# The router of both attentions: four batches at once, weights stationary in four column groups, logits turned back

### What does this kernel compute?

```python
# x: (16 batches, 112 tokens, 256); 8 experts in both layers
x = x + tanh(g_xattn[0]) * xattn0(layernorm(x), ctx, mask, ...)
xn = layernorm(x)
scores = xn @ router_DE                      # (16*112, 256) @ (256, 8), layer 0
x = x + tanh(g_ffn[0]) * moe0(xn, top1 of scores, shared expert)
x = x + tanh(g_xattn[1]) * xattn1(layernorm(x), ctx, ...)
xn = layernorm(x)
logits = (xn @ Wr) / sqrt(256)               # (16*112, 256) @ (256, 8), layer 1
x = x + tanh(g_ffn[1]) * moe1(xn, top2 of logits + rb, shared expert)
```

### Which lines change?

The router ran once for each batch, with the 112 tokens as stationary weights and the 8 router columns moving. Now it runs once for four batches, in the passes 8, 12, 16 and 20 of each attention. The stationary weights are the router's: both layers' 8 columns padded with zeros to 32, in one of the four column groups of the array for each batch, and the batch's 112 tokens move. The result is the turned logits, 128 partitions (4 batches of 32) by 112 tokens. ACT copies them to SBUF after `pT`, PE turns them by one 128x112 transpose (into a free part of bank 5, or of bank 3 for the last group), and ACT writes the logits after the query. PE's transpose stands in its stream after the transposes of the probabilities and ahead of the next pass. Both layers' router weights now share one tile, cleared by GpSimd before the loads.

```diff
@@ -214,7 +214,7 @@
         exp_first = f.take(1)
         bqbk = f.take(KD)
         gates_raw, tanh_g = f.take(4), f.take(4)
-        route_w = [f.take(KD, E), f.take(KD, E)]
+        route_w = f.take(KD, P // GT)
         rb_bc = f.take(E)
         logits = f.take(NB, E)
         mv = f.take(2, 6, 2)
@@ -267,6 +267,7 @@
             if l.n == 0:
                 a.cross = ar.take(2, D)
             a.xn = ar.take(2, D)
+            a.logitsT = ar.take(T)
             k = Arena((KT, 0, 1792))
             if l.n == 0:
                 a.Aqk, a.Wv, a.gp, a.bp, a.vbias = k.take(KD, D), k.take(KD, D), k.take(D), k.take(D), k.take(D)
@@ -321,8 +322,10 @@
             a.final_read = both_layers("a_final_read", l, NB)
             a.xn_ready = both_layers("a_xn_ready", l, NB)
             a.xnturn_done = both_layers("a_xnturn_done", l, NB)
-            a.router_done = both_layers("a_router_done", l, NB)
-            a.logits_ready = both_layers("a_logits_ready", l, NB)
+            a.router_done = both_layers("a_router_done", l, NB // GT)
+            a.logitsT_ready = both_layers("a_logitsT_ready", l, NB // GT)
+            a.logits_turned = both_layers("a_logits_turned", l, NB // GT)
+            a.logits_ready = both_layers("a_logits_ready", l, NB // GT)
             a.xnT_ready = both_layers("a_xnT_ready", l, NB)
             a.rstd_ready = both_layers("a_rstd_ready", l, NB + 7)
             a.mask_in0 = both_layers("a_mask_in0", l, 8 * NB)
@@ -469,6 +472,12 @@
         bias_own = sem("bias_own")
         dve_last = sem("dve_last")
 
+        def turned_logits(b):
+
+            if b < NB - 1:
+                return ps[0:T, 5, SJ * T:SJ * T + P]
+            return ps[0:T, 3, 264 + T:264 + T + P]
+
         def load_expert(eng, l, e4, s):
 
             g_w, u_w, b_w = expert_w[l.n]
@@ -788,10 +797,9 @@
                         nc.scalar.copy(a.pT[0:SR], ps[0:SR, 5, 0:SJ * T].rearrange("p (j t) -> p j t", j=SJ)
                                        ).then_inc(a.pT_ready.sem, 1)
                     b = i - 5
-                    if has(b):
-                        act.wait_ge(a.router_done.sem, a.router_done.at(b + 1))
-                        nc.scalar.activation(tile_of(logits, b), ps[0:T, 3, 264:264 + E], ACT.Copy,
-                                             scale=1.0 if l.n == 0 else SCALE).then_inc(a.logits_ready.sem, 1)
+                    if has(b) and b % GT == GT - 1:
+                        act.wait_ge(a.router_done.sem, a.router_done.at(b // GT + 1))
+                        nc.scalar.copy(a.logitsT, ps[:, 3, 264:264 + T]).then_inc(a.logitsT_ready.sem, 1)
                     b, v = i + 2, (u + 2) % 4
                     if has(b):
                         act.wait_ge(a.q_done.sem, a.q_done.at(b + 1))
@@ -805,6 +813,12 @@
                             ins = nc.scalar.activation(cq[0:T, v:v + 1], ps[0:T, 3, 256:257], ACT.Identity,
                                                        bias=c0[0:T])
                         ins.then_inc(a.q_ready.sem, 1)
+                    b = i - 5
+                    if has(b) and b % GT == GT - 1:
+                        act.wait_ge(a.logits_turned.sem, a.logits_turned.at(b // GT + 1))
+                        turned = turned_logits(b).rearrange("p (b c) -> p b c", b=GT)
+                        nc.scalar.activation(logits[0:T, b + 1 - GT:b + 1], turned[:, :, l.n * E:(l.n + 1) * E], ACT.Copy,
+                                             scale=1.0 if l.n == 0 else SCALE).then_inc(a.logits_ready.sem, 1)
                 loop(body)
 
             def first_chunk(l, c):
@@ -1096,13 +1110,16 @@
                     if due(upto(i + 2, NB)):
                         pe.wait_ge(a.q_ready.sem, a.q_ready.at(upto(i + 2, NB)))
 
-                    if isinstance(i, int) and due(upto(b, NB)):
-                        pe.wait_ge(a.logits_ready.sem, a.logits_ready.at(upto(b, NB)))
-                    if has(b):
+                    if has(b) and b % GT == GT - 1:
                         pe.wait_ge(a.xnT_ready.sem, a.xnT_ready.at(b + 1))
+                        if due(b // GT):
+                            pe.wait_ge(a.logits_ready.sem, a.logits_ready.at(b // GT))
+                        w = P // GT
                         for k in range(KD):
-                            ins = mm(ps[0:T, 3, 264:264 + E], xnT[:, k, b * T:(b + 1) * T], route_w[l.n][:, k], start=(k == 0),
-                                     stop=(k == KD - 1))
+                            for j in range(GT):
+                                ins = mm(ps[j * w:(j + 1) * w, 3, 264:264 + T], route_w[:, k],
+                                         xnT[:, k, (b + 1 - GT + j) * T:(b + 2 - GT + j) * T], start=(k == 0),
+                                         stop=(k == KD - 1))
                         ins.then_inc(a.router_done.sem, 1)
                     b = i + 2
                     if has(b):
@@ -1133,10 +1150,16 @@
                         pe.wait_ge(a.probs_ready.sem, a.probs_ready.at(b + 1))
                         if due(b):
                             pe.wait_ge(a.pT_ready.sem, a.pT_ready.at(b))
+                        if due(upto(b - 5, NB) // GT):
+                            pe.wait_ge(a.logits_ready.sem, a.logits_ready.at((b - 5) // GT))
                         for j in range(SJ):
                             ins = nc.tensor.transpose(ps[0:SR, 5, j * T:(j + 1) * T],
                                                       a.probs[0:T, j * SR:(j + 1) * SR], ident[0:T, 0:T])
                         ins.then_inc(a.pT_done.sem, 1)
+                    b = i - 5
+                    if has(b) and b % GT == GT - 1:
+                        pe.wait_ge(a.logitsT_ready.sem, a.logitsT_ready.at(b // GT + 1))
+                        nc.tensor.transpose(turned_logits(b), a.logitsT, ident).then_inc(a.logits_turned.sem, 1)
                 loop(body)
 
             def first_chunk(l, c):
@@ -2019,6 +2042,8 @@
             pool.wait_ge(ident_ready, 4)
             g_.affine_select(out=before, in_=ones_b, compare_op=ALU.is_gt, fill=0.0, base=0, pattern=[[1, T]],
                              channel_multiplier=-1).then_inc(ident_ready, 1)
+            pool.wait_ge(ident_ready, 5)
+            g_.memset(route_w, 0.0).then_inc(ident_ready, 1)
 
             a = A[0]
             pool.dma_start(a.Wv, Wv.rearrange("(k p) e -> p k e", p=P)).then_inc(wv_in, 16)
@@ -2028,8 +2053,9 @@
             pool.dma_start(a.gp, ln_p_g.partition_broadcast(P)).then_inc(small_in, 16)
             pool.dma_start(a.bp, ln_p_b.partition_broadcast(P)).then_inc(small_in, 16)
             pool.dma_start(a.vbias, bv.partition_broadcast(P)).then_inc(small_in, 16)
+            pool.wait_ge(ident_ready, 6)
             for n in range(2):
-                pool.dma_start(route_w[n], router_w[n].rearrange("(k p) e -> p k e", p=P)).then_inc(small_in, 16)
+                pool.dma_start(route_w[:, :, n * E:(n + 1) * E], router_w[n].rearrange("(k p) e -> p k e", p=P)).then_inc(small_in, 16)
             pool.dma_start(rb_bc, rb.partition_broadcast(P)).then_inc(small_in, 16)
             pool.dma_start(b1_c, w1_b.rearrange("(k p) -> p k", p=P), allow_slow_non_contiguous=True
                            ).then_inc(small_in, 16)
```

More of the change, by code:

```diff
@@ L497, in attention_left @@
             eng.wait_ge(a.final_read.sem, a.final_read.at(NB))
-            eng.wait_ge(a.logits_ready.sem, a.logits_ready.at(NB))
+            eng.wait_ge(a.logits_ready.sem, a.logits_ready.at(NB // GT))
             eng.wait_ge(a.xnT_ready.sem, a.xnT_ready.at(NB))
@@ L1234, in shared @@
                     back(l, 0, c)
-                pe.wait_ge(a.logits_ready.sem, a.logits_ready.at(NB))
+                pe.wait_ge(a.logits_ready.sem, a.logits_ready.at(NB // GT))
                 pe.wait_ge(a.xnT_ready.sem, a.xnT_ready.at(NB))
```

### What does the profiler show before the change?

One profiled execution on the slowest core, in us unless ns is written; L12 is line 12 of the kernel. 1 busy time (PEld: TensorE's weight loads), 2 busy tenths in 40 slices (PEclk: granted clock), 3 DMA queues, 4 the chain that ended last, 5 costly groups with the idle time before them and its releaser, 6 DMA issues.

```text
span 794.8 us, 17816 instructions
## 1 busy us (share of the span) xinstructions
PE 767.0 (97%) x5566; PEld 488.6 (61%) x5566; DVE 512.0 (64%) x1543; ACT 371.4 (47%) x753; POOL 203.8 (26%) x371
## 2 busy tenths in 40 slices
PE   7999999999999999999999999999899999999986
PEld 6788887656655555555678888765534444444444
DVE  4689876472265555553376666659667877787747
ACT  2778875331121221221154555533257777777730
POOL 5433333411112222211011011023213344333310
PEclk9899999999999999999999999999999999999999
DMA  7577678300400010111375673400001111111117
GB/s 195 130 215 211 192 197 308 126 0 0 131 21 28 27 42 27 31 32 32 113 216 163 212 249 116 158 24 1 26 15 49 42 42 48 49 42 42 41 50 250
DMA packets 50774, 77.38 MB, mean 97 GB/s; under 512 B 7830, under 2 KB 33948, under 8 KB 50684
## 3 DMA queue, kind: packets, MB, share of 16 engines
q1 hardware_dynamic: 25936, 37.91, 16.4%
q10 hardware_dynamic: 19612, 24.92, 9.8%
q0 software_dynamic: 5136, 13.41, 5.7%
HBM read 64.39 MB, written 11.83 MB: 96 GB/s over the span
## 4 chain that ended last, share of the span: by engine, by line
PE 80%; DVE 7%; issue 2%; DMA 2%; ACT 1%; POOL 1%; SPq 1%; DVEq 0%; ACTq 0%; POOLq 0%
PE ps L1345 25%; PE ps L1375 12%; PE ps L1197 7%; PE ps L1227 7%; PE ps L1087 4%; PE ps L1387 4%; PE ps L1034 4%; PE ps L1078 3%; PE ps L1157 3%; PE ps L1124 3%; PE ps L1118 2%; PE ps L1065 2%; PE ps L1291 1%; PE ps L1137 1%; PE ps L1104 1%
## 5 line engine op out<-in xcount | busy, mean ns | idle before, releaser
L2136 POOL DMA_INDIRECT returned<-work,ints x48 | 58.3, 1215 | 236.9 <-DVE work L1944 153.7
L1345 PE MATMUL ps<-expert_weights,work 128*32 x720 | 109.0, 595 | 1.6 <-issue 0.7
L1345 PE MATMUL ps<-work 128*32 128x512 f32 x240 | 108.6, 595 | 0.0
L1375 PE MATMUL ps<-expert_weights,work 128*32 (+1 forms) x456 | 106.3, 379 | 2.0 <-ACT xn_turned L896 2.0
L1904 DVE COPY expert_weights<-expert_weights 128x1024 f32 x120 | 81.0, 693 | 41.7 <-PE ps L1345 35.3
L1375 PE MATMUL ps<-work 128*32 128x256 f32 (+1 forms) x624 | 90.9, 379 | 0.0
L1345 PE MATMUL ps<-expert_weights,layer_constants 128*64 x288 | 89.0, 462 | 0.4 <-issue 0.4
L1375 PEld LDWEIGHTS ps<-expert_weights,work 128*32 128x32 f32 (+1 forms) x456 | 55.8, 123 | 53.3 <-issue 25.0
L932 ACT COPY work<-ps 128x512 f32<-128x512 f32 x48 | 28.2, 587 | 115.4 <-PE ps L1387 115.4
L1375 PE MATMUL ps<-xn_turned,work 128*32 128x256 f32 (+1 forms) x312 | 75.2, 379 | 0.0
L1345 PE MATMUL ps<-xn_turned,layer_constants 128*64 128x352 f32 x216 | 73.6, 463 | 0.0
(11 more groups left out here) (341 smaller groups left out, 1740.5 us busy)
## 6 DMA issues: line engine op xcount, KB each, us to landing
expert_weights<-in_L_ffn_W_dram ACTq DMA_DIRECT2D x24, 512.0 KB, 6.1
work<-in_ctx_dram SPq DMA_DIRECT2D x32, 336.0 KB
expert_weights<-in_L_ffn_w_eDF_dram ACTq DMA_DIRECT2D x8, 704.0 KB, 5.2
expert_weights<-in_L_ffn_w_eDF_dram SPq DMA_DIRECT2D x8, 704.0 KB, 9.4
xn_rows<-expert_weights ACTq DMA_DIRECT2D x32, 112.0 KB, 3.5
work<-returned SPq DMA_DIRECT2D x16, 224.0 KB, 4.6
expert_weights<-mask_rows SPq DMA_DIRECT2D x16, 164.1 KB, 4.3
expert_weights<-in_L_ffn_w_eFD_dram ACTq DMA_DIRECT2D x4, 640.0 KB, 9.3
```

The source lines that it names most:

```text
L1345: ins = mm(ps[lo:hi, 2 * half + h, 0:l.FH], m.gT[:, u % 2, k, lo:hi], w, start=(k == 0), stop=(k == KD - 1))
L1375: ins = mm(ps[lo:hi, 7, 0:D], m.midT[:, c, lo:hi], w, start=(c == 0), stop=(c == l.FC - 1))
L2136: g_.indirect_dma_start(out=yg[l.n][:, :], out_offset=bass.IndirectOffsetOnAxis(ap=slot_dest[:, i:i + 1], axis=0), in_=m.yo[:, i % 2], in_ ...
```

### How fast was the old version?

| | |
|---|---|
| median of 3 runs | 796.11 us |
| profiled execution, its time / its span | 796.49 us / 794.8 us |
| busy share of the span: PE, VectorE (DVE), ACT | 97%, 64%, 47% |
| 80 to 92 us (attention 0): PE, DVE, ACT busy | 12.00, 10.99, 9.92 us |
| 456 to 468 us (attention 1): PE, DVE, ACT busy | 12.00, 7.74, 6.00 us |
| granted PE clock in both stretches | 1.00 |
| router matmuls (L1104), whole kernel | 128 instructions |
| logits out of PSUM (L793), whole kernel | 32 instructions, 5.8 us, mean 180 ns |

### What did the forecast say?

Both attentions were taken as bound by PE: 796.1 - 12 (router removed) + 4.5 (grouped router and transposes) + 8 (stops) = 796.6 us, put at 796.9 because DVE and ACT are nearly full in attention 0; range 792.5 to 799.5 us.

### What happened to the run time?

The edit cost 0.68% of the run time.

The changed kernel takes 801.36 us (median of 8 runs, 798.51 to 803.3) against 796.04 us (8 runs) before: a ratio of 1.0068 (95% interval 1.0049 to 1.0087), 5.3 us slower. Its profiled execution took 802.91 us, with a span of 801.1 us. The prediction had 796.9 us in a range that ended at 799.5 us.

The account below looks back on a forecast made before the run.

Parts of the forecast that it names:

- PE's stop for the turn-back: Passes 8 and 12: transpose waits for ACT's logits copy, about 1 us in attention 1, 1.4 to 2 in attention 0.
- the removal: Router step of 0.40 us leaves PE's stream in each pass; over 32 passes about 12 us saved, perhaps less in the last.
- this limit: Attention 0: DVE (VectorE) and ACT nearly full too, so not all saving arrives; likeliest time 796.9 instead of 796.6 us.
- The added instructions: Grouped router on PE: four steps 0.4 to 0.5 us, transpose 0.1 us; eight groups cost about 4.5 us.
- The ends of the attentions: Passes 16 and 20: no probabilities to turn, PE waits about 0.7 us for router and copy; last passes perhaps save less.
- The strongest way named to the other side: Stops half as long because ACT is freed and PE issues earlier: near 793 us; faster by over 0.2% had chance 0.29.

Follow-up runs that it names:

- the early copy: Changed kernel, PE's order kept, with ACT's copy of the turned logits right behind the router (router to bank 4, turned logits to bank 6): 798.63 us, ratio 1.0037.

### Why was the prediction wrong?

**The main cause of the measured 5.3 us is PE's stop for the turn-back.** A pass is one turn of the attention's loop over the batches. Passes 8, 12, 16 and 20 do the router of a group of four batches; the others are called ordinary here. In passes 8 and 12 of both attentions PE (TensorE) has nothing in its stream between the transposes of the probabilities and the transpose of the logits, which waits for a copy by ACT (ScalarE). These passes grew from 6.49 to 8.79 and 8.09 us in attention 0 and from 6.95 to 8.27 us twice in attention 1. With that transpose moved behind the next pass's scores, and ACT's writing of the logits with it, they took 7.08, 7.07 and 7.26 us, and the kernel 795.86 us instead of 801.36. The prediction foresaw this stop, at about 1 us in attention 1 and 1.4 to 2 us in attention 0. Measured by that run it is 1.0 us, and 1.7 and 1.0 us. This step was right in attention 1, and a little high in attention 0.

**The step that failed is the removal: "Over 32 passes that is about 12 us".** It was to pay for the stop. It rested on the sentence ahead of it, that both attentions are bound by PE and so what counts is what PE issues. A router step is 0.40 us long, but most ordinary passes became only 0.13 us (attention 0) and 0.10 us (attention 1) shorter. Over passes 5 to 14, the eight passes without a group gave back 2.3 and 1.5 us, where 8 x 0.40 = 3.2 us each was forecast. That PE is full says that it sets the pace, not by how much: the distance to the next limit is what a pass can win. In attention 0 that is VectorE, which at 6.36 us a pass has no idle time left. In attention 1 it is VectorE's share of a chain: scores, the maximum, VectorE's other work, its read of the output bank, PE's product into the same bank just ahead of the query, scores. Both were shown by cutting two VectorE operations short by 0.26 us: ordinary passes of the changed kernel fell by 0.26 us, to 6.10 and 6.59 us, and those of the kernel before stayed, so that nearly the full 0.40 us then lay between the two kernels. And the kernel before with four batches' router in one pass, in its old form and with no more PE instructions, took 802.01 us: its ordinary passes won the same 0.1 us and its group passes grew by 1.2 to 1.5 us.

The prediction did name this limit, for attention 0 alone, and gave it 0.3 us. The profile of before had the number: VectorE was busy for 10.99 of 12 us in attention 0, so a pass of 6.49 us held about 5.94 us of its work, before any gap that its dependences need; and passes 2 to 4 of attention 1, which have no router yet (nor the two transposes that feed it), already lasted 6.85 us against 6.95 with both. So taking the router out of a pass there could win no more than 0.10 us. In attention 0 those early passes, 5.9 us, say less, since they lack VectorE's last normalization too.

**The added instructions were sized nearly right.** From its first weight load to the next product's, the router of a group took PE 0.52 us where 0.4 to 0.5 was forecast, and a transpose about 0.1 us. Its loads also started about 0.2 us later behind the product ahead of them than in the old form, so a group cost about 0.7 us and the eight about 5.7 us, besides the transposes. The Trainium skill, "TensorEngine Tiling (Array Packing)", section "When to Use Tiling", names just this exchange of stationary and moving operand, with four column groups at 32 columns; the trace agrees on PE's own time, 0.52 us against 1.57 us for the same four batches in the old form. Its section "PSUM Bottleneck" warns that the copy out of PSUM may become the bottleneck after such a speed-up. Here PE does wait for that copy, but the copy itself takes 0.25 us: what costs is its place in ACT's stream and the way to ACT and back.

**The ends of the attentions were undersized.** Each end, from pass 15 to the expert choice, was forecast at about +0.1 us (six routers of 0.40 us out, two groups of 0.55 us in, two stops of 0.7 us); measured are +1.2 and +0.6 us. In attention 0 the stops were 0.37 us in pass 16 and 0.94 us in pass 20, where PE's next product starts 1.69 us after the router instead of 0.32, since ACT has two operations of the shared expert (0.54 and 0.53 us) ahead of the copy. Passes 18 and 19 did not get shorter at all: PE waited there for ACT's normalized activations before the change too, 1.07 us at one place and 1.39 us after it, so what the router left was waited away.

**The sum.** Over passes 5 to 14 the forecast's own terms give about +0.6 us in attention 0 (-3.2 for eight passes, +0.4 for the instructions of two groups, +3.4 for two stops) and -0.8 in attention 1 (stops of 1 us); measured are +1.6 and +1.2. With the ends that makes 4.6 us in the two attentions, where the forecast came out at less than 1. Of the difference 2.6 us are the saving that did not arrive in the ordinary passes of 5 to 14, and 1.6 us the ends. The strongest way named to the other side, stops half as long, did not happen. What is left between 4.6 and 5.3 us is within the spread of the start and the clock described below.

### What carries over to other kernels?

Before counting the instructions that a change takes from a full engine, look for a pass of the same loop that does without them but has the rest, in the prologue or the drain. Its length shows the next limit; in attention 1 it said 0.10 us where the instructions said 0.40. An engine with an in-order stream that hands a result to another and takes it back must have work between the two; a transpose put one step later in the stream, behind work that was ready, was worth 5.5 us of 801. Work gathered from four passes into one only pays if that one has room for it: here the ordinary passes won 0.1 us each, and the group pass took all of what was put in.

### What did the runs show of the hardware?

PE's clock differs between executions at the same place. Ahead of the table of the expert choice in layer 1, PE waits 2.6 us for VectorE in both kernels and then runs the same eight matmuls (timeline of PE; changed kernel first, then before):

```profile
568.75 3.67 PE L1220 MATMUL ps<-expert_weights 128*112 128x256 f32 x8 [2.60 <-DVE x_stream L1676]
```

```profile
564.35 1.98 PE L1197 MATMUL ps<-expert_weights 128*112 128x256 f32 x8 [2.58 <-DVE x_stream L1653]
```

The granted clock of the stretch, changed kernel from 568 us, then before from 563 us (third number from the end):

```profile
568.00:572.00 4.00, 3.25 (x8) 2.34 (x9) 1.22 (x3) 0.00 (x0) 0.00 (x0) 0.61 0.00 0
```

```profile
563.00:568.00 5.00, 3.65 (x43) 2.89 (x44) 2.31 (x8) 0.00 (x0) 0.00 (x0) 1.00 0.00 0
```

A mean of 0.61 is a stretch mostly at the lower of the two levels, 1.2 GHz of 2.4; with its eight matmuls 1.7 us longer it is that much of the 6.3 us between the two profiled spans. The stage took 41.9 us in the profiles of the changed kernel, the one with the transpose later and the grouped old form, and 40.3 us in those of before and of the early copy. In the kernel before with the two VectorE operations cut short, whose router is unchanged, it took 41.7 us, with the same eight matmuls in 3.37 us. So it does not follow the router's form; whether the change makes it more frequent stays open. The start to pass 5 varied as well, from 55.4 to 59.0 us, and the granted clock of the first 30 us does not order it: it was 1.00 at 55.4 us, 0.96 at 59.0 us and 0.94 at 57.9 us. The stops themselves, up to 1.56 us, cost no clock: it was 1.00 from 80 to 92 us and, in attention 1, from 466 to 482 us.

PE takes the grouped router a little late. Behind the same context product, its 128x32 weight loads start 1.63 us after that product's first load, and the 128x112 loads of the old form 1.44 us after it; 0.17 us without a load follow before the next product's. No run here separates the cause.
